# LSH attention on one core: rotations copied to SBUF by ScalarE, and a new order of the window sums, the denominators, the marks and the residual

**Profile.** How to read it: one execution, slowest core, us unless ns; L and a number is a source line. 1 busy time by engine, 2 the same in 40 slices (tenths; PEclk the granted TensorE clock), 3 DMA queues, 4 the chain that set the end, 5 groups by cost and what they waited for, 6 DMA issues and landing times. The chain is left out here.

```text
span 1689.4 us, 26966 instructions
## 1 busy us (share of the span) xinstructions
PE 1206.4 (71%) x10371; PEld 890.1 (53%) x10371; DVE 1063.7 (63%) x2234; ACT 704.1 (42%) x1107; POOL 416.7 (25%) x412
## 2 busy tenths in 40 slices
PE   4996568859588585785867847799795233876765
PEld 2775445546455464564645624467574113765654
DVE  3664677677767687676867754453498667555521
ACT  3663433534535355353443422444694611222221
POOL 6700000000000000000000000760243502788887
PEclk9997757868868698796887877799797555899897
DMA  7800000000000000000000000000012201333333
GB/s 80 54 4 7 0 1 2 1 1 1 1 2 2 0 2 1 2 2 1 2 1 1 2 1 1 13 0 0 10 51 67 78 6 55 52 57 66 54 56 35
DMA packets 52345, 32.59 MB, mean 19 GB/s; under 512 B 15616, under 2 KB 48384, under 8 KB 52224
## 3 DMA queue, kind: packets, MB, share of 16 engines
q0 software_dynamic: 16128, 15.02, 8.2%
q1 hardware_dynamic: 36096, 15.89, 3.5%
HBM read 17.00 MB, written 13.89 MB: 18 GB/s over the span
## 5 line engine op out<-in xcount | busy, mean ns | idle before, releaser
L1235 POOL CAST at_cp<-at_cn 128x128 f32<-128x128 bf16 x64 | 16.8, 297 | 907.0 <-DVE at_cn L757 708.0
L764 DVE TENSOR_TENSOR at_ee<-ps,at_ee 128x1024 f32<-128x1024 f32 x128 | 150.8, 1219 | 65.9 <-PE ps L967 64.0
L1988 ACT ACTIVATE ex_ht<-ps,ex_bs 128x256 f32<-128x256 f32 x160 | 66.8, 470 | 207.3 <-PE ps L1939 201.5
L1129 ACT ACTIVATE at_ee<-ps 128x2048 f32<-128x2048 f32 x64 | 120.1, 1877 | 75.7 <-PE ps L920 75.4
L1817 POOL DMA_INDIRECT out_dram<-ex_yw,gather_i x80 | 127.8, 1598 | 40.5 <-issue 21.9
L967 PE MATMUL ps<-at_wm,at_ctm 32*128 32x256 f32 x1024 | 109.3, 436 | 29.5 <-DVE at_wm L777 18.6
L920 PE MATMUL ps<-at_qf,at_kf 32*128 32x256 f32 x1024 | 87.6, 461 | 37.4 <-ACT at_ee L1129 22.9
L1802 POOL DMA_INDIRECT ex_xg<-expert_rows,gather_i x80 | 82.1, 1026 | 99.5 <-DVE gather_i L1852 75.4
L967 PEld LDWEIGHTS ps<-at_wm,at_ctm 32*128 32x128 f32 x1024 | 72.1, 205 | 57.1 <-DVE at_ee L764 26.7
L941 PE MATMUL ps<-at_ee,at_cp 128*32 128x256 f32 x1024 | 96.9, 544 | 5.2 <-ACT at_mt L1153 5.2
L676 DVE TENSOR_REDUCE at_hi<-ps 128x64 f32<-128x2048 f32 x32 | 73.3, 2291 | 38.4 <-PE ps L884 38.4
(11 more groups left out here) (300 smaller groups left out, 2728.9 us busy)
## 6 DMA issues: line engine op xcount, KB each, us to landing
out_dram<-x SPq DMA_DIRECT2D x16, 256.0 KB, 2.3
expert_rows<-ro_xh SPq DMA_DIRECT2D x16, 256.0 KB, 2.4
ex_we<-in_ew_dram SPq DMA_DIRECT2D x16, 256.0 KB, 3.4
ex_xg<-expert_rows,gather_i POOLq DMA_INDIRECT x80, 2.5
out_dram<-ex_yw,gather_i POOLq DMA_INDIRECT x80, 3.3
x<-in_emb_dram,f_ids POOLq DMA_INDIRECT x64, 5.1
f_w<-in_W_dram SPq DMA_DIRECT2D x4, 256.0 KB, 3.4
const<-in_consts_dram SPq DMA_DIRECT2D x1, 567.5 KB
```

The lines of the kernel that those rows point to most:

```text
L764: nc.vector.tensor_tensor(e2, ps[:, j:j + 2, :].rearrange("p b w -> p (b w)"), e2, ALU.mult)\
L1129: nc.scalar.activation(ee[:, b % 2, t, :, :].rearrange("p h w -> p (h w)"), ps[:, 4:8, :].rearrange("p b w -> p (b w)"), ACT.Exp).then_inc ...
```

**Timings so far.**

| | before |
|---|---|
| median of 3 runs | 1693.04 us (1679.85 to 1694.76) |
| the profiled execution | 1691.38 us |
| its span | 1689.4 us |
| TensorE (PE) busy | 1206.4 us, 71% |
| VectorE (DVE) busy | 1063.7 us, 63% |
| ScalarE (ACT) busy | 704.1 us, 42% |
| GpSimd (POOL) busy | 416.7 us, 25% |
| 500 to 1000 us, inside the attention | PE 364.46, DVE 366.23, ACT 221.18 us busy, granted clock 0.82 |
| 500 to 517 us, one step | PE 14.72, DVE 14.32, ACT 8.81 us busy, granted clock 1.00 |

**Task.**

```python
qk = (x @ Wqk).reshape(b, s, H, DH).transpose(0, 2, 1, 3)          # H = 8 heads, DH = 16
v = (x @ Wv).reshape(b, s, H, DH).transpose(0, 2, 1, 3)
rot = jnp.einsum('bhsd,hrdk->bhrsk', qk, rots)                      # 4 hashes, 32 rotations
buckets = jnp.argmax(jnp.concatenate([rot, -rot], -1), -1)
order = jnp.argsort(buckets, axis=-1)
inv = jnp.argsort(order, axis=-1)
...
kk = jnp.concatenate([k, jnp.roll(k, 1, axis=3)], axis=4)           # a chunk of 64 and the one before
scores = jnp.einsum('bhrcwd,bhrcud->bhrcwu', sqk, kk) / jnp.sqrt(jnp.float32(DH))
attn = jax.nn.softmax(scores, axis=-1)
out = jnp.einsum('bhrcwu,bhrcud->bhrcwd', attn, vv).reshape(b, H, NHASH, s, DH)
out = jnp.take_along_axis(out, inv[..., None], axis=3).mean(axis=2)
```

**Patch.** ScalarE gets a new operation, `copy_rot`, which copies the 128x2048 rotations from PSUM into the tile `k_tm` (under the name `turned`), free at that time. The extremes and marks of all groups but the first read that copy, and the scores that follow in the same banks wait for the copy and no longer for the marks. In a step TensorE issues the rotation ahead of the turn of the chunk numbers, the sums ahead of the windows, the denominators ahead of `attend`, and `back` ahead of the output and of the scores. VectorE takes the window sum behind the extremes, then the sign and winner operations (now `winners`), the inverted denominators, and only then the marks; the residual comes behind the spread, and the second fill of a step waits for it. In the last step of a group the turn of the fourth marks moves in from the step before, and the index and the scores move behind the four fills. At the start of a group the rotation goes ahead of the search's result, and the scores ahead of the denominators.

```diff
                 k_tm = psb("k_tm", [P, TG * H, 32])
+                turned = k_tm
...
                         rot = ps[:, 4:8, :].rearrange("p j (y k) -> p (j y) k", k=NK)
+                        rsb = turned[:].rearrange("p x w -> p (x w)").rearrange("p (y k) -> p y k", k=NK)
...
                             link(nc.vector.reciprocal(nrm[:, 0, :], nrm[:, 0, :]))
+                            nc.vector.memset(k_tm[:, :, DH:DH + 1], 0.25)
                             nc.vector.scalar_tensor_tensor(
                                 out=k_tm[:, :, 0:DH], in0=q_tm[:, :, 0:DH], scalar=0.25,
                                 in1=nrm[:, 0, :].unsqueeze(2).broadcast_to((P, TG * H, DH)), op0=ALU.mult, op1=ALU.mult)\
                                 .then_inc(s_qk, 1)
...
+                        def extremes(g, p):
                             m = g * GB + p
-                            if first:
-                                dve.wait_ge(s_qv, 4)
-                            else:
-                                dve.wait_ge(s_ht, m)
-                            nc.vector.tensor_tensor(hits, rot, lo_[:].unsqueeze(2).broadcast_to((P, 2 * XR, NK)),
+                            link = Chain(dve, c_hash, (g - 1) * (GB * K_HASH) + (p * K_HASH + 3 * GB))
+                            dve.wait_ge(s_copy, (g - 1) * GB + p + 1)
+                            nc.vector.tensor_reduce(hi[:], rsb, AX.X, ALU.max)
+                            link(nc.vector.tensor_reduce(lo_[:], rsb, AX.X, ALU.min))
+
+                        def winners(g, p):
+                            link = Chain(dve, c_hash, (g - 1) * (GB * K_HASH) + (p * K_HASH + 3 * GB + 1))
+                            link(nc.vector.scalar_tensor_tensor(out=pos_wins[:], in0=lo_[:], scalar=-1.0, in1=hi[:],
+                                                                op0=ALU.mult, op1=ALU.is_le))
+                            signs(p)
+                            nc.vector.copy_predicated(lo_[:], pos_wins[:], hi[:]).then_inc(s_lo, 1)
+
+                        def mark(g, p):
+                            dve.wait_ge(s_lo, (g - 1) * GB + p + 1)
+                            dve.wait_ge(s_ht, g * GB + p)
+                            nc.vector.tensor_tensor(hits, rsb, lo_[:].unsqueeze(2).broadcast_to((P, 2 * XR, NK)),
                                                     ALU.is_equal).then_inc(s_hit, 1)
...
                         def window_sum(n):
                             dve.wait_ge(s_d, n + 1)
+                            dve.wait_ge(s_mts, n + 1)
                             nc.vector.tensor_tensor(ws[:], d_ps, mt[:], ALU.mult).then_inc(s_xw, 1)
 
                         def invert(n):
@@ -794,10 +818,12 @@
                                     extremes(g + 1, b + 1)
                                 window_sum(n + 1)
                                 if more:
+                                    winners(g + 1, b + 1)
+                                invert(n + 1)
+                                if more:
                                     mark(g + 1, b + 1)
-                                invert(n + 1)
+                                spread(n + 1)
                                 residual(n)
-                                spread(n + 1)
...
                                 window_sum(n + 1)
                                 if front:
+                                    winners(g + 2, 0)
+                                invert(n + 1)
+                                if front:
                                     mark(g + 2, 0)
-                                invert(n + 1)
                                 spread(n + 1)
...
-                        def fill(n, i):
+                        def fill(n, i, after=None):
                             t, j0 = i // 2, 2 * (i % 2)
                             if i < 2:
                                 pe.wait_ge(s_wm, n + 1)
+                                if after is not None:
+                                    pe.wait_ge(s_x1, after)
                             else:
                                 pe.wait_ge(s_a, n * 4 + i - 1)
...
-                            elif b < 3 and more:
+                            elif more:
                                 pe.wait_ge(s_keys, (g + 1) * GB + b)
                             fill(n, 0)
-                            fill(n, 1)
+                            fill(n, 1, after=n if b else None)
                             if b < 3:
                                 pe.wait_ge(s_exp, (n + 1) * 2 + 1)
                                 scores(n + 1, u, b + 1, 1)
                             elif more:
-                                index(g + 1, 3, 6)
-                                pe.wait_ge(s_keys, (g + 1) * GB + GB)
-                                scores(n + 1, v, 0, 0)
+                                turn_hits(g + 1, 3, 4)
                             fill(n, 2)
                             fill(n, 3)
                             if b < 3:
-                                pe.wait_ge(s_a, n * 4 + 3)
-                                turn_c(n + 1, u, b + 1)
                                 if more:
                                     pe.wait_ge(s_exp, (n + 1) * 2 + 2)
                                     rotate(g + 1, v, b + 1)
-                                windows(n + 1)
-                                pe.wait_ge(s_mts, n + 2)
-                                if more:
-                                    turn_hits(g + 1, b, 0)
+                                pe.wait_ge(s_a, n * 4 + 3)
+                                turn_c(n + 1, u, b + 1)
                                 pe.wait_ge(s_a, n * 4 + 4)
                                 sums(n + 1, b + 1)
+                                windows(n + 1)
+                                if more:
+                                    pe.wait_ge(s_mts, n + 2)
+                                    turn_hits(g + 1, b, 0)
+                                denominators(n + 1)
+                                attend(n, u, b)
                                 if more:
                                     index(g + 1, b, 0)
-                                attend(n, u, b)
-                                denominators(n + 1)
+                                back(n + 1)
                                 output(n)
                                 if b < 2:
                                     pe.wait_ge(s_exp, (n + 1) * 2 + 2)
                                     if more:
-                                        pe.wait_ge(s_hit, (g + 1) * GB + b + 2)
+                                        pe.wait_ge(s_copy, g * GB + b + 2)
                                     scores(n + 2, u, b + 2, 0)
-                                elif more:
-                                    turn_hits(g + 1, 3, 4)
-                                back(n + 1)
                             else:
...
                                 if more:
+                                    index(g + 1, 3, 6)
+                                    pe.wait_ge(s_keys, (g + 1) * GB + GB)
+                                    scores(n + 1, v, 0, 0)
                                     pe.wait_ge(s_exp, (n + 1) * 2 + 1)
                                     scores(n + 1, v, 0, 1)
...
                         def start_group(g, v, n, ahead, u):
+                            if ahead is not None:
+                                pe.wait_ge(s_qkf, ahead * 2 + 2)
+                                rotate(ahead, u, 0)
                             turn_chunks(g)
                             pe.wait_ge(s_c, g + 1)
                             turn_c(n, v, 0)
-                            if ahead is not None:
-                                pe.wait_ge(s_qkf, ahead * 2 + 2)
-                                rotate(ahead, u, 0)
+                            sums(n, 0)
                             windows(n)
-                            pe.wait_ge(s_mts, n + 1)
-                            sums(n, 0)
-                            denominators(n)
                             pe.wait_ge(s_exp, n * 2 + 2)
                             if ahead is not None:
-                                pe.wait_ge(s_hit, ahead * GB + 1)
+                                pe.wait_ge(s_copy, (ahead - 1) * GB + 1)
                             scores(n + 1, v, 1, 0)
+                            denominators(n)
                             back(n)
...
+                        def copy_rot(g, p):
+                            m = g * GB + p
+                            act.wait_ge(s_rot, m + 1)
+                            act.wait_ge(s_hit, m)
+                            nc.scalar.activation(turned[:].rearrange("p x w -> p (x w)"),
+                                                 ps[:, 4:8, :].rearrange("p b w -> p (b w)"), ACT.Identity).then_inc(s_copy, 1)
+
...
                                 exps(n + 1, b + 1, 1)
+                                if more:
+                                    copy_rot(g + 1, b + 1)
```

(49 more changed lines are left out.)

**Effect.** The edit cost 3.8% of the run time.

The changed kernel takes 1756.45 us (median of 4 runs, 1755.51 to 1756.9), the kernel before 1693.9 us over the runs beside it: a ratio of 1.0385, 95% interval 1.0326 to 1.0444. The change makes it 62.5 us slower. The profiled execution has a span of 1753.5 us, against 1689.4 us.

A forecast was written before the change was run, and what follows sets the result against it. VectorE set the pace of steps b = 0 to 2; the change makes them a chain through three engines. Some 7 us lost there, less 2 us or nothing gained, gives net 5 us in seven groups: 35 us, 1728 us, range 1690 to 1768.

The forecast's parts named there:

- VectorE's work stays, a ScalarE pass comes in between: Steps b = 0 to 2: VectorE's reduces and marks keep their size; a 1.9 us ScalarE pass comes between rotation and extremes.
- The three steps cost 7 us in a group: Steps b = 0 to 2: a chain through three engines makes 16.7 us into 18.7 to about 20 us, some 7 us a group.
- The last step of a group and the group's start, net 2 us gained or nothing: Step b = 3 into the next group: later ScalarE work costs about 3.4 us, earlier TensorE work gives back 2.5 and 2.7 us.
- the later key on ScalarE: Last step: the fourth key comes later, normalisation goes ahead of the exponentials; residual, squares and guards move by about 3.4 us.
- the early rotation: Start of a group: issuing the rotation early gives back 2.5 us.
- scores and denominators (2.7 us): Start of a group: early denominators and scores give back about 2.7 us more, somewhat less at a low TensorE clock.
- The way to the other side: TensorE overlaps more, three steps keep 16.7 us, only the group's start gains 5 us seven times: 1658 us; faster by over 1%: 0.14.

**Why the prediction was right, and where it missed.**

The prediction said slower, 1728 us with 1690 to 1768 us; 1756.45 us was measured, 62.5 us more than before where 35 us were forecast. The direction held, and so did the mechanism of the three first steps. The net of the last step, which was to be a gain of 2 us, was a loss of 2.4 us.

**The main cause.** TensorE was given attend, the product of weights and values, and the key index behind the denominators, which need VectorE's window sum, and the same change delayed that sum by a 1.88 us copy on ScalarE. TensorE idles 2.07 us for the sum and then has attend and index to do before the step can be closed. Shown from both sides: in the changed kernel, attend alone put back ahead of the denominators gave 1683.6 us, 73 us less; in the kernel before, the denominators alone put ahead of attend and index gave 1750.2 us, 61 us more than the 1689.6 us beside it. The copy is the second half: taken out of the changed kernel it gave 1689.1 us, 67 us less, put alone into the kernel before it gave 1753.6 us against 1682.4 us. The halves don't add up: with both undone the changed kernel took 1670.5 us, 86 us less. With the rest of the new order in place, either one alone costs only 13 to 19 us over these 1670.5 us; it is the two together that make the changed kernel slow.

**VectorE's work stays, a ScalarE pass comes in between: right.** The step of the kernel before was said to be bound by VectorE, and the copy to take hardly anything from VectorE's work. The maximum took 2286 ns from SBUF and 2291 ns from PSUM, the marks 2228 against 2280 ns, and also 2236 ns from PSUM in the kernel without the copy. The Trainium skill, in "VectorE: DVE Perf Modes", section "Rules for kernel authors", says to "copy PSUM→SBUF first if you'll do many ops" as one of two choices for work on matmul outputs; its section "The perf-mode tier table" gives reduces and f32 tensor-tensor operations one rate from either memory. This trace agrees with the table; by these rows the copy could only pay by freeing the banks.

**The three steps cost 7 us in a group: right, by way of levels that were too low.** The step was laid out as a chain, with the rotation, the copy, the extremes and the window sum at 11.6 us, and then all that TensorE owes in its order, 7.1 us. Forecast were steps of 18.7 to 20 us instead of 16.7 us, all at full clock. Measured were 20.3, 21.2 and 20.0 us against 18.3, 18.3 and 17.6 us, so 7.35 us. Both levels were missed by over 1 us because both kernels spend part of their steps at half clock. That the two misses were nearly of one size, 1.3 and 1.5 us a step, and so left the difference right, is luck. What was not seen is that in the changed kernel the clock falls right where the path runs. In one step the granted clock was 0.97 over the 2.05 us in which TensorE waited, and 0.50 over the next 6.7 us, which hold attend:

```profile
505.75:507.80 2.05, 0.01 (x1) 0.00 (x0) 2.02 (x3) 1.88 (x1) 0.00 (x0) 0.97 0.00 0
507.80:514.50 6.70, 6.69 (x47) 4.04 (x48) 3.15 (x5) 0.92 (x3) 0.00 (x0) 0.50 0.01 2
```

(Windows of the changed kernel: stretch, its length, busy us of TensorE, weight loads, VectorE, ScalarE and GpSimd, granted clock, DMA.) Attend takes 3.64 us there and 1.93 us at full clock. The kernel before pays for slow stretches too: its step from 518.25 us took 18.9 us instead of 16.7 us, with the sums at 3.64 us and VectorE waiting 1.37 us for them:

```profile
526.25 3.64 PE L941 MATMUL ps<-at_ee,at_cp 128*32 128x256 f32 x32
...
529.96 0.42 DVE L769 TENSOR_TENSOR at_ws<-ps,at_mt 128x256 f32<-128x256 f32 x1 [1.37 <-PE ps L941]
```

In the changed kernel, TensorE waits over 2 us ahead of the denominators in 18 of the 21 steps, and attend takes 2.8 to 3.6 us in each of these. The Trainium skill, in "TensorE: Matmul & The Clock Gate", section "Part 1: The HAM clock gate", says of this clock that "the default state is throttled, and activity releases the throttle"; the falls behind these waits agree with it. That the wait is the reason is not shown all the same: with the denominators alone put ahead in the kernel before, TensorE waited 1.84 to 1.94 us in eight steps, and in five of them attend still ran in 1.93 us.

**The last step of a group and the group's start, net 2 us gained or nothing: wrong, and the main miss.** It was said that the later key on ScalarE costs 3.4 us, and that the early rotation (2.5 us), scores and denominators (2.7 us) give back 5.2 us. The cost was nearly right: ScalarE's normalisation began 3.6 us later behind the first weighing and the search ended 4.2 us later (39.15 instead of 34.91 us, mean of six groups); the last step's old order, put back alone, gave 1734.1 us, 22.3 us less for the whole kernel. The give-back was mis-sized: from the end of the search to the product with the mask it took 12.95 instead of 15.34 us, so 2.4 us came back and not 5.2 us, and from there to the next weighing it took 3.5 instead of 2.9 us. Together the step grew by 2.4 us. The early rotation brought 0.8 us and not 2.5 us. It took 2.09 us at half clock and went in front of the turn of the chunk numbers, for which VectorE waited 1.58 us instead of 0.49 us, and the 1.88 us copy came between it and the extremes, which then waited 0.47 us for the copy. The early scores and denominators brought 1.3 us and not 2.7 us from the window sum to the product with the mask: in the step looked at, VectorE was busy with the marks until that product began at 610.35 us, and the inverted denominators, taken by 608.3 us, waited on ScalarE behind exponentials and a table load until 608.98 us. Over the seven groups the last steps lost 18.4 us where 14 us were to be gained, 32 us off; the three other steps were 2.5 us off, and the last group and the rest of the span gave back 5.8 us. Together that is 29 us by the profiled executions and 27.5 us by the medians.

**The way to the other side**, that TensorE overlaps more than was laid out and the kernel comes out faster at 1658 us, did not happen in the changed kernel. With attend ahead of the denominators and without the copy the rest of the new order came part of the way, 1670.5 us, 0.85% under the kernel before beside it. It came by another road than the one named: the three steps fell to 16.4 us from 18.0 us, while the last step stayed longer than before (55.8 against 53.2 us).

**What to carry to other kernels.**

In an engine's queue, put what is already ready ahead of what waits for another engine: here TensorE sat idle for 2.07 us with attend ready behind the denominators, and one exchanged line was worth 73 us of 1756. Before adding a copy that frees a buffer early, ask whether the copy stands on the chain that sets the step; and when two edits lengthen one chain, measure each alone and both together, as here 73 and 67 us made 86 us. Measure them also in the order in which they are to stand: in the order of before each alone cost 61 and 71 us, in the new one 19 and 13 us. A price worked out at full clock can be too low: here it left out the up to 1.7 us that attend takes longer at half clock. And when work is moved ahead to fill an idle time, ask what it is now in front of: the rotation moved ahead by the change gave 0.8 us and not 2.5 us.

**What the runs showed of the hardware.**

The granted clock did not follow the busy share. The changed kernel with attend moved forward held 1.00 over 52 us in which TensorE was busy for 42.70 us (82%), while the kernel before, with 18.13 us of 20 us busy (91%) and no idle time of over 0.7 us in between, was granted 0.83. The first of them had idle times of up to 0.96 us. Windows of the two kernels, in that order:

```profile
485.00:537.00 52.00, 42.70 (x567) 29.93 (x559) 44.05 (x57) 29.42 (x39) 0.53 (x2) 1.00 0.01 2
```

```profile
517.00:537.00 20.00, 18.13 (x217) 12.92 (x217) 14.33 (x16) 9.28 (x11) 0.00 (x0) 0.83 0.01 2
```

Part of what put the kernel with attend moved forward ahead of the kernel before is this: its second and third steps of all seven groups run at a clock of 1.00 in 17.2 us, where those of before take 16.5 to 19.4 us, the long ones with a clock of 0.82. What brings the clock down in the kernel before, without a long wait in front of it, was not tried and stays open.
